# Graph network and expert layer on one core: routing in six groups of four and two of two, its steps spread over four slots, the fills of the region ends issued later

## The chip, the cores and the metric

The kernel runs on one core of one Trainium2 chip. The metric is the device time of one execution in microseconds (us), median of several runs.

## The reference

The input is 128 graphs of 128 nodes with 128 features, and one 128 x 128 adjacency matrix of whole numbers for each graph. Two layers follow one another:

```python
# graph layer, on xn = layernorm(x)
h = einsum('bnf,fu->bnu', xn, W_msg)
msg_sum = einsum('bij,biu->bju', a, h)
deg = sum(a, axis=1)
messages = where(deg > 0, msg_sum / max(deg, 1), 0)
x = x + relu(xn @ W_upd + messages + bias)

# expert layer, on xf = layernorm(x), 16384 tokens, 8 experts of width 256
probs = softmax(xf @ gate_w + gate_b)
cw = the two largest probs of a token at their experts, 0 elsewhere
y = sum over e of cw[:, e] * (gelu(xf @ W1[e] + b1[e]) @ W2[e] + b2[e])
x = x + y
```

## The kernel before, in words

**Graph stage.** A tile is four graphs (G = 4), so there are 32 tiles. Every engine runs the same loop over slots k, from -9 (STATS_AHEAD = 9) to 32, and works in slot k on different tiles: VectorE takes the statistics of x for a tile up to nine ahead (`row_statistics`, L706), ScalarE normalises tile k + 3 (`normalise`, L578), TensorE transposes tile k + 2 (`turn_xn1`, L1161), multiplies tile k + 1 by the weights (`project`, L1168) and by the adjacency (`aggregate`, L1185), and transposes and gates tile k (`turn_x2`, L1178; `gate`, L1194). VectorE's slot k begins with the degrees of tile k (`degrees`, L755), which wait for its aggregation, goes on with the mean of the messages (L775) and the output of the graph layer (L783), on which TensorE's transpose of tile k waits, and with its statistics (L792). The order of all of this is written out by hand for each engine.

**Groups.** Small steps are done for several tiles at once. NORM_GROUPS says how many tiles share the ten steps of the first norm (`first_norm`, L716), whose reciprocal root comes from ScalarE as a guess (`first_guess`, L608). ROUTE_GROUPS says how many share the nine steps of the second norm (`second_norm`, L796) and the 27 steps of routing (`route`, L833). The steps of routing run over the slots of the following group; SHARES says up to which step each of these slots goes. `routes(1)` does one step if the slot's share has one left, `routes(ROUTE)` at the slot's end does the rest. Step 17 (L904) marks each token's pair of experts (28 pairs), step 18 (L909) counts them with a scan; TensorE's `place` (L1203) waits for both, and step 23 (L930) for its product; step 26 (L943) gives each token its row in a scratch tensor in memory. Step 27 (L949) releases GpSimd, which issues for each graph of the group one indirect transfer of 128 rows into scratch (L551), 128 in all. Most steps wait by a semaphore for the one before.

**Between the stages.** Each pair of experts has a region in scratch. Behind the last row of each, 256 slots are filled with zeros (`fill`, L393, 133 KB, one for each of the 28 pairs): SP issues fills 0 to 3 (L441), ScalarE 4 to 11 (L670), both as soon as the counts are known, and GpSimd 12 to 27 (L561), behind its last scatter. VectorE works out the plan of the expert tiles (L1019 to L1089). SP loads the first weights (L461), waits for all scatters and loads rows (L454); tile t < 28 also waits for fill t.

**Expert stage.** 91 tiles of 256 rows, all of one pair of experts: VectorE normalises (L1102), TensorE transposes and does both products (L1248 to L1271), ScalarE copies and does the GELU (L675, L682), VectorE combines (L1130, L1135), and GpSimd writes the rows out by an indirect transfer (L566). Rows are loaded up to eight tiles ahead, weights up to four.

Of the kernel before, what the change touches and what calls it, by code (L numbers as in the profile page):

```python
# [14 lines left out]
GRAPHS = 128  # L15
G = 4
# [20 lines left out]
W1_ROW = 2 * H + HC  # L37


NORM_GROUPS = [1, 3] + 7 * [4]  # L40
ROUTE_GROUPS = [1, 1, 2] + 5 * [4] + 4 * [2]
SIZES = sorted(set(ROUTE_GROUPS))
MOST = 4 * G
STATS_AHEAD = 9
# [8 lines left out]
DEG = 3  # L53
ROUTE = 27

SHARES = {1: [27], 2: [18, 27], 3: [9, 18, 27], 4: [9, 18, 27, 27]}


SP_FILLS = 4
ACT_FILLS = 12  # L60

ROWS_AHEAD = 3
ROWS_RING = 8
# [9 lines left out]
def inside(k):  # L73
    return 0 <= k < TILES
# [55 lines left out]
def takes_powers(k):  # L130

    share, last = route_share(k), route_share(k - 1)
    if share and share[1] <= 9 and share[2] > ROUTE:
        return share[0]
    if last and last[1] <= 9 < last[2] <= ROUTE:
        return last[0]
    return None
# [7 lines left out]
def gnn_moe(nc, x, adj, w_msg, w_upd, gnn_bias, gate_w, gate_b, w1, b1, w2, b2, out, scratch, w1_dram):  # L145
# [5 lines left out]
    with ctx:  # L151
# [241 lines left out]
        def fill(engine, at, p):  # L393
            engine.dma_start(scratch[bass.ds(at, SLOTS)].rearrange("(q s) c -> q (s c)", s=SUB), zeros[:])\
                  .then_inc(filled[p], 16)
# [87 lines left out]
        def _(pool):  # L483
# [46 lines left out]
            for j, n in enumerate(ROUTE_GROUPS):  # L530
                for k in range(ROUTE_FIRST[j], ROUTE_FIRST[j] + n):
# [18 lines left out]
                    for g in range(G * k, G * k + G):  # L550
                        pool.indirect_dma_start(scratch, bass.IndirectOffsetOnAxis(rows_at[:, g:g + 1], 0), pay(g),  # L551
                                                None, bounds_check=NP * REGION - 1, oob_is_err=False)\
                            .then_inc(scattered, 16)

            pool.wait_ge(fill_ready, 1)
            for first_p in range(ACT_FILLS, NP, 8):
                _, at = nc.values_load_multi_w_load_instructions(
                    fill_row[0:1, first_p:first_p + 8], engines=[mybir.EngineType.Pool],
                    min_val=0, max_val=NP * REGION - SLOTS)
                for i in range(8):  # L560
                    fill(pool, at[i], first_p + i)  # L561

            for t in range(PTILES):
# [7 lines left out]
        def _(act):  # L571
# [6 lines left out]
            def normalise(k):  # L578
                act.wait_ge(ln1_step, LN1 * (group_of(NORM_FIRST, k) + 1))
                wait(act, t1_done, k - 1)  # L580
                for g in range(G):
                    at = slice(G * k + g, G * k + g + 1)
                    last = nc.scalar.activation(xn1[:, k % 2, g], xs[:, k % X_RING, g], ACT.Identity, bias=shift1[:, at],  # L583
                                                scale=rstd1[:, at])
                last.then_inc(xn1_ready, 1)

            def keep_xt1(k):
                act.wait_ge(t1_done, k + 1)
                wait(act, h_done, 2 * (k - 1))
                nc.scalar.activation(xt1[:, k % 2], ps_t1[:], ACT.Copy).then_inc(xt1_ready, 1)  # L590
# [40 lines left out]

            for k in range(-STATS_AHEAD, TILES + 1):
                powers_of = takes_powers(k)
                if inside(k + 2) and k + 2 > 0:
                    keep_xt1(k + 2)
                if powers_of is not None and not TAKES_LATE[powers_of]:
                    take_powers(powers_of)
                    take_second_power(powers_of)
                if inside(k + 1):
                    keep_h(k + 1, 0)  # L640
                    keep_h(k + 1, 1)
                if inside(k):
                    keep_xt2(k)
                if inside(k + NORM_AHEAD) and k + NORM_AHEAD > 0:
                    normalise(k + NORM_AHEAD)
                if inside(k + CAST_AHEAD):
                    cast_adj(k + CAST_AHEAD)
                if norm_ends(k) is not None:
                    first_guess(norm_ends(k))
                if k == -STATS_AHEAD:  # L650

                    normalise(0)
                    keep_xt1(0)
                if ends(ROUTE_GROUPS, k) is not None:
                    second_guess(ends(ROUTE_GROUPS, k))
                if powers_of is not None and TAKES_LATE[powers_of]:
                    take_powers(powers_of)
                    take_second_power(powers_of)
                if k == 3:
                    act.wait_ge(w1_in, 3 * 16)  # L660
                    nc.scalar.activation(w1_block[:, :, 0:H], w1_raw[:], ACT.Copy).then_inc(w1_hi_ready, 1)
# [1 line left out]
            nc.scalar.preload_act_table_set("gelu_and_others")  # L663
            act.wait_ge(fill_ready, 1)
            act.wait_ge(plan_consts, 1)
            _, at = nc.values_load_multi_w_load_instructions(
                fill_row[0:1, SP_FILLS:ACT_FILLS], engines=[mybir.EngineType.Activation],
                min_val=0, max_val=NP * REGION - SLOTS)
            for p in range(SP_FILLS, ACT_FILLS):
                fill(act, at[p - SP_FILLS], p)  # L670

            def round_xt(t):
                act.wait_ge(xt_done, t + 1)
# [12 lines left out]
            for t in range(-2, PTILES):  # L686
                if 0 <= t + 2 < PTILES:
                    round_xt(t + 2)
                if 0 <= t + 1 < PTILES:
                    gelu(t + 1, 0)  # L690
                    gelu(t + 1, 1)

        @block.vector
        def _(dve):
# [84 lines left out]
            def graph_output(k):  # L779
                dve.wait_ge(pre_ready, k + 1)  # L780
                if G * k >= EARLY:
                    dve.wait_ge(w1_stored, 16)
                nc.vector.scalar_tensor_tensor(pays(G * k, G)[:, :, 0:P], pre[:, k % 2], 0.0, xs[:, k % X_RING],  # L783
                                               ALU.max, ALU.add).then_inc(x2_ready, 1)
# [167 lines left out]
            for k in range(-STATS_AHEAD, TILES + 1):  # L952
                norm, second = norm_ends(k), ends(ROUTE_GROUPS, k)

                norm_dev, second_dev = norm_ends(k - 1), ends(ROUTE_GROUPS, k - 1)
                routed, step, behind = route_share(k) or (None, 0, 0)
                early, late = (stats_of(k) + [TILES, TILES])[:2]

                def routes(count):

                    nonlocal step
                    for _ in range(count):
                        if step < behind:
                            route(routed, step)
                            step += 1

                degrees(k, 1)
                first_norm(norm_dev, 6)
                degrees(k, 2)
                first_norm(norm_dev, 7)  # L970
                degrees(k, 3)
                row_statistics(early, 0)
                if inside(k):
                    mean_messages(k)
                first_norm(norm_dev, 8)
                row_statistics(early, 1)
                if inside(k):
                    graph_output(k)
                first_norm(norm_dev, 9)
                second_norm(second_dev, 6)  # L980
                row_statistics(early, 2)
                first_norm(norm_dev, 10)
                second_norm(second_dev, 7)
                row_statistics(early, 3)
                second_norm(second_dev, 8)
                row_statistics(late, 0)
                row_statistics(late, 1)
                output_statistics(k, 0)
                second_norm(second_dev, 9)
                row_statistics(late, 2)  # L990
                row_statistics(late, 3)
                output_statistics(k, 1)
                routes(1)
                first_norm(norm, 1)
                routes(1)
                first_norm(norm, 2)
                first_norm(norm, 3)
                routes(1)
                output_statistics(k, 2)
                routes(1)  # L1000
                first_norm(norm, 4)
                output_statistics(k, 3)
                routes(1)
                first_norm(norm, 5)
                routes(1)
                second_norm(second, 1)
                second_norm(second, 2)
                second_norm(second, 3)
                second_norm(second, 4)
                routes(1)  # L1010
                second_norm(second, 5)
                if k == 1 - STATS_AHEAD:
                    centre_weights()
                routes(ROUTE)

# [140 lines left out]
        def _(pe):  # L1156
# [60 lines left out]
                                 skip_group_check=True).then_inc(place_done, 1)  # L1217

            for k in range(-STATS_AHEAD, TILES + 1):
                if inside(k + 2):  # L1220
                    turn_xn1(k + 2)
                if inside(k + 1):
                    project(k + 1)
                if inside(k):
                    turn_x2(k)
                if inside(k + 1):
                    aggregate(k + 1)
                if inside(k):
                    gate(k)
                share = route_share(k)  # L1230
                if share and share[1] <= 18 < share[2]:
                    place(share[0])

            J = len(ROUTE_GROUPS)
# [75 lines left out]
```

## Time and profile before

| | us |
|---|---|
| runs | 607.97, 610.07, 611.03 |
| median | 610.07 |
| profiled execution | 610.77 |
| its span | 609.1 |

In the span TensorE is busy for 505.0 us (83%), VectorE 514.0 (84%), ScalarE 332.1 (55%), GpSimd 331.7 (54%). The share of an engine over the whole span mixes the graph stage, the border and the expert stage, so the profile is read by stretches: tables of stretches give the busy time of each engine in a stretch, the granted clock of TensorE as a share of 2.4 GHz, and the busy share of the DMA engines with their rate. A timeline row has start, duration, engine, line and operation, and in brackets how long the engine was idle before it and what ended that.

### The profile page before, as it was taken

Reading aid. Unit: us, or ns where it says so; the run is one execution under the profiler, and the core shown is the slowest. Engines: PE = TensorE matmul, PEld = TensorE weight load, DVE = VectorE, ACT = ScalarE, POOL = GpSimd, SP = SyncE. Lnnn points to the kernel's source line nnn. Section 1 sums busy time; section 2 is a strip of 40 time slices with the busy share of each in tenths; the row PEclk is TensorE's granted clock in tenths of the full one; section 3 lists DMA queues with packets and bytes.
Section 4 is the critical chain, followed back from the end, with each engine's and each line's share of the span. In section 5 each row is a group of like instructions: output and inputs, shape, how many; then the busy total and the mean of one; then the engine's idle time right before and its main releaser. Section 6 shows DMA issues by size and latency. Waiting matters only on the chain.

```text
span 609.1 us, 15623 instructions
## 1 busy us (share of the span) xinstructions
PE 505.0 (83%) x3810; PEld 467.5 (77%) x3810; DVE 514.0 (84%) x2176; ACT 332.1 (55%) x812; POOL 331.7 (54%) x375
## 2 busy tenths in 40 slices
PE   1858888888888884108999999999999999999992
PEld 0647666677666673008999999999999999999992
DVE  5599889989998888606988999989889989998982
ACT  4757476777775652004555555555555555555550
POOL 3024142755767777473555555555555565555554
PEclk9988799999997886557999999999999999999997
DMA  7944833444311111596776777787777787777720
GB/s 225 238 122 135 265 105 91 147 121 134 115 42 49 56 51 54 147 256 187 222 224 198 221 212 218 240 235 234 218 214 238 222 235 221 210 213 231 202 81 1
DMA packets 92200, 104.00 MB, mean 171 GB/s; under 512 B 14035, under 2 KB 63469, under 8 KB 92112
## 3 DMA queue, kind: packets, MB, share of 16 engines
q1 hardware_dynamic: 79168, 80.27, 46.4%
q0 software_dynamic: 11216, 21.44, 10.7%
q10 hardware_dynamic: 1728, 1.29, 0.9%
q8 instruction: 34, 0.56, 0.4%
q14 instruction: 54, 0.44, 0.2%
HBM read 79.90 MB, written 26.56 MB: 175 GB/s over the span
## 4 chain that ended last, share of the span: by engine, by line
DVE 64%; issue 14%; PE 9%; DVEq 4%; DMA 2%; POOL 2%; ACT 2%; POOLq 1%; ACTq 0%; SPq 0%
DVE xn L1102 8%; DVE with_low L1110 8%; DVE plus_low L1130 8%; DVE with_both L1115 7%; DVE xt_lo L1094 5%; DVE pre L775 5%; PE ps_h L1175 4%; DVE st L792 3%; DVE st L712 2%; DVE result L1135 2%; DVEq L1115 2%; DVE pay_early L783 2%; ACT xn L583 1%; POOL scratch L551 1%; DVEq L1110 1%
## 5 line engine op out<-in xcount | busy, mean ns | idle before, releaser
L566 POOL DMA_INDIRECT out<-result,out_at x182 | 183.3, 1007 | 142.4 <-DVE result L1135 112.2
L1271 PE MATMUL ps_y<-w_all,gel 128*128 x1456 | 177.0, 275 | 0.0
L1271 PEld LDWEIGHTS ps_y<-w_all,gel 128*128 128x128 f32 x1456 | 170.0, 192 | 0.0
L682 ACT ACTIVATE gel<-ps_hid,w_s 128x256 f32<-128x256 f32 x364 | 143.0, 475 | 32.4 <-PE ps_hid L1262 31.4
L551 POOL DMA_INDIRECT scratch<-pay_early,rows_at x80 | 82.0, 1025 | 105.7 <-issue 54.9
L675 ACT ACTIVATE xt_hi<-ps_xt 128x256 fp32r<-128x256 f32 x91 | 35.0, 385 | 139.7 <-PE ps_xt L1248 136.2
L1260 PE MATMUL ps_hid<-xt_hi,w_s 128*128 128x256 f32 x364 | 110.6, 304 | 0.0
L1261 PE MATMUL ps_hid<-xt_lo,w_s 128*128 128x256 f32 x364 | 102.9, 283 | 0.0
L1262 PE MATMUL ps_hid<-xt_hi,w_s 128*128 128x256 f32 x364 | 102.7, 282 | 0.0
L1115 DVE SCALAR_TENSOR_TENSOR with_both<-b_rows,pay_c,with_low 128x128 f32<-128x128 f32 x182 | 56.0, 349 | 25.9 <-DVE with_low L1110 25.9
L1175 PE MATMUL ps_h<-w_c,xt 128*128 128x256 f32 x256 | 71.8, 431 | 0.0
L1102 DVE TENSOR_SCALAR xn<-pay_c 128x128 f32<-128x128 f32 x182 | 54.2, 341 | 18.7 <-DMA pay_c<-scratch 18.7
L1261 PEld LDWEIGHTS ps_hid<-xt_lo,w_s 128*128 128x128 f32 x364 | 69.6, 191 | 0.0
L1260 PEld LDWEIGHTS ps_hid<-xt_hi,w_s 128*128 128x128 f32 x364 | 69.5, 191 | 0.0
L1262 PEld LDWEIGHTS ps_hid<-xt_hi,w_s 128*128 128x128 f32 x364 | 69.2, 190 | 0.0
L1175 PEld LDWEIGHTS ps_h<-w_c,xt 128*128 128x128 f32 x256 | 54.3, 223 | 7.8
L1248 PE MATMUL ps_xt<-ident,xn 128*128 128x128 f32 x182 | 39.1, 297 | 23.7 <-DVE xn L1102 23.6
L551 POOL DMA_INDIRECT scratch<-pay_late,rows_at x48 | 47.3, 986 | 20.2 <-issue 19.3
L1135 DVE SCALAR_TENSOR_TENSOR result<-ps_y,pay_c,plus_low 128x128 f32<-128x128 f32 x182 | 55.5, 347 | 3.2
L1110 DVE SCALAR_TENSOR_TENSOR with_low<-b_rows,pay_c 128x128 f32<-128x128 f32 x182 | 56.4, 349 | 0.1
L1130 DVE SCALAR_TENSOR_TENSOR plus_low<-ps_y,pay_c,with_both 128x128 f32<-128x128 f32 x182 | 55.0, 344 | 0.7 <-PE ps_y L1271 0.7
L583 ACT ACTIVATE xn<-xs,shift,rstd 128x128 f32<-128x128 f32 x128 | 52.4, 484 | 1.8 <-DVE shift L753 1.8
(169 smaller groups left out, 716.6 us busy)
## 6 DMA issues: line engine op xcount, KB each, us to landing
w_s<-w_dram SPq DMA_DIRECT2D x182, 257.0 KB
pay_c<-scratch SPq DMA_DIRECT2D x91, 133.0 KB
xs<-in_x SPq DMA_DIRECT2D x32, 256.0 KB, 3.5
adjs<-in_adj SPq DMA_DIRECT2D x32, 256.0 KB, 3.9
out<-result,out_at POOLq DMA_INDIRECT x182
scratch<-zeros POOLq DMA_DIRECT2D x16, 133.0 KB, 4.8
w_dram<-w_block POOLq DMA_DIRECT2D x1, 2056.0 KB, 9.3
scratch<-pay_early,rows_at POOLq DMA_INDIRECT x80
```

The source lines that it names most:

```text
L551: pool.indirect_dma_start(scratch, bass.IndirectOffsetOnAxis(rows_at[:, g:g + 1], 0), pay(g), None, bounds_check=NP * REGION - 1, oob_is_e ...
L566: pool.indirect_dma_start(out_rows, bass.IndirectOffsetOnAxis(out_at[:, t % OUT_RING, s:s + 1], 0), result[:, t % OUT_RING, s], None, boun ...
L682: last = nc.scalar.activation(gel[:, t % 2, HC * i + c], ps_hid[:, t % 2, i, c], ACT.Gelu, bias=bias[:, c:c + 1])
L1102: last = nc.vector.tensor_scalar(xn2[:, t % 2, s], held[:, s, 0:P], held[:, s, RSTD:RSTD + 1], held[:, s, SHIFT:SHIFT + 1], ALU.mult, ALU.add)
L1110: last = nc.vector.scalar_tensor_tensor(with_low[:, s], b2_rows[:, bass.ds(a * P, P)], held[:, s, W_LOW:W_LOW + 1], held[:, s, 0:P], ALU.m ...
L1115: last = nc.vector.scalar_tensor_tensor(with_both[:, t % 2, s], b2_rows[:, bass.ds(b * P, P)], held[:, s, W_HIGH:W_HIGH + 1], with_low[:, ...
L1130: last = nc.vector.scalar_tensor_tensor(plus_low[:, s], ps_y[t % 2][:, s, 0], held[:, s, W_LOW:W_LOW + 1], with_both[:, t % 2, s], ALU.mul ...
L1175: last = nc.tensor.matmul(ps_h[:, g], xt1[:, k % 2, g], w_c[:, 0:2 * P], start=True, stop=True)
L1260: nc.tensor.matmul(to, hi, xt_hi[:, t % 2], start=True, stop=False)
L1261: nc.tensor.matmul(to, hi, xt_lo[:, t % 2], start=False, stop=False)
L1262: last = nc.tensor.matmul(to, lo, xt_hi[:, t % 2], start=False, stop=True)
L1271: last = nc.tensor.matmul(ps_y[t % 2][:, s, i], gel[:, t % 2, HC * i + c, s * P:s * P + P], w2_all[:, c, bass.ds(e * P, P)], start=c == 0, ...
```

## The change

ROUTE_GROUPS goes from five fours and four twos to six fours and two twos, and a four's 27 steps are shared 7, 7, 6, 7 over four slots in place of 9, 9, 9, 0. A new function `routes_early` puts steps between the first instructions of a slot; the degrees, the norms and the statistics are reordered so that steps alternate. TensorE's `place` for shares that end between 18 and 23 moves to the next slot, behind the projection. Tile 1 gets a norm group of its own; `keep_xt1(0)` and the centring of the weights come one slot later, the projection of tile 0 and the copies of its h come ahead of the transpose of tile 1. Of the fills, SP issues three; ScalarE waits for all scatters, issues three (3 to 5) and the other eight (6 to 13) two at a time between its work on the first four expert tiles; GpSimd waits until the rows of tile 1 have landed and issues fourteen (14 to 27).

```diff
-NORM_GROUPS = [1, 3] + 7 * [4]
-ROUTE_GROUPS = [1, 1, 2] + 5 * [4] + 4 * [2]
+NORM_GROUPS = [1, 1, 2] + 7 * [4]
+ROUTE_GROUPS = [1, 1, 2] + 6 * [4] + 2 * [2]
...
-SHARES = {1: [27], 2: [18, 27], 3: [9, 18, 27], 4: [9, 18, 27, 27]}
-
-
-SP_FILLS = 4
-ACT_FILLS = 12
+SHARES = {1: [27], 2: [18, 27], 3: [9, 18, 27], 4: [7, 14, 20, 27]}
+
+
+SP_FILLS = 3
+ACT_FILLS = 14
...
             pool.wait_ge(fill_ready, 1)
-            for first_p in range(ACT_FILLS, NP, 8):
+            pool.wait_ge(rows_in[1], 16)
+            for first_p in range(ACT_FILLS, NP, 7):
...
             for k in range(-STATS_AHEAD, TILES + 1):
                 powers_of = takes_powers(k)
+                if k == -1:
+                    keep_h(0, 0)
+                    keep_h(0, 1)
...
-                if inside(k + 1):
+                if inside(k + 1) and k >= 0:
                     keep_h(k + 1, 0)
                     keep_h(k + 1, 1)
...
                 if k == -STATS_AHEAD:
-
                     normalise(0)
+                if k == 1 - STATS_AHEAD:
                     keep_xt1(0)
...
-            for p in range(SP_FILLS, ACT_FILLS):
-                fill(act, at[p - SP_FILLS], p)
+            act.wait_ge(scattered, 16 * GRAPHS)
+            for p in range(SP_FILLS, SP_FILLS + 3):
+                fill(act, fill_at[p - SP_FILLS], p)
...
                     gelu(t + 1, 0)
                     gelu(t + 1, 1)
+                for p in range(SP_FILLS + 7 + 2 * t, min(SP_FILLS + 9 + 2 * t, ACT_FILLS)):
+                    fill(act, fill_at[p - SP_FILLS], p)
...
+                def routes_early(count):
+
+                    if second_dev is None and routed is not None and ROUTE_GROUPS[routed] == 4:
+                        routes(count)
+
                 degrees(k, 1)
-                first_norm(norm_dev, 6)
+                row_statistics(early, 0)
                 degrees(k, 2)
-                first_norm(norm_dev, 7)
+                row_statistics(early, 1)
                 degrees(k, 3)
-                row_statistics(early, 0)
+                routes_early(1)
                 if inside(k):
                     mean_messages(k)
-                first_norm(norm_dev, 8)
-                row_statistics(early, 1)
+                routes_early(1)
+                first_norm(norm_dev, 6)
                 if inside(k):
                     graph_output(k)
+                second_norm(second_dev, 6)
+                first_norm(norm_dev, 7)
+                row_statistics(early, 2)
+                second_norm(second_dev, 7)
+                first_norm(norm_dev, 8)
+                routes_early(1)
+                output_statistics(k, 0)
+                second_norm(second_dev, 8)
                 first_norm(norm_dev, 9)
-                second_norm(second_dev, 6)
-                row_statistics(early, 2)
+                routes_early(1)
+                output_statistics(k, 1)
+                second_norm(second_dev, 9)
                 first_norm(norm_dev, 10)
-                second_norm(second_dev, 7)
+                routes_early(1)
                 row_statistics(early, 3)
-                second_norm(second_dev, 8)
-                row_statistics(late, 0)
-                row_statistics(late, 1)
-                output_statistics(k, 0)
-                second_norm(second_dev, 9)
-                row_statistics(late, 2)
-                row_statistics(late, 3)
-                output_statistics(k, 1)
+                routes(1)
+                for g in range(G):
+                    row_statistics(late, g)
+                output_statistics(k, 2)
                 routes(1)
                 first_norm(norm, 1)
-                routes(1)
                 first_norm(norm, 2)
                 first_norm(norm, 3)
-                routes(1)
-                output_statistics(k, 2)
+                output_statistics(k, 3)
                 routes(1)
                 first_norm(norm, 4)
-                output_statistics(k, 3)
-                routes(1)
-                first_norm(norm, 5)
-                routes(1)
                 second_norm(second, 1)
                 second_norm(second, 2)
                 second_norm(second, 3)
+                first_norm(norm, 5)
                 second_norm(second, 4)
                 routes(1)
                 second_norm(second, 5)
-                if k == 1 - STATS_AHEAD:
+                if k == 2 - STATS_AHEAD:
                     centre_weights()
                 routes(ROUTE)
...
             for k in range(-STATS_AHEAD, TILES + 1):
+
+                if k == -1:
+                    project(0)
                 if inside(k + 2):
                     turn_xn1(k + 2)
-                if inside(k + 1):
+                if inside(k + 1) and k >= 0:
                     project(k + 1)
+                last = route_share(k - 1)
+                if last and last[1] <= 18 < last[2] <= 23:
+                    place(last[0])
...
-                if share and share[1] <= 18 < share[2]:
+                if share and share[1] <= 18 and share[2] > 23:
                     place(share[0])
```

## Rows read from the trace of the kernel before

**Rows 1.** The page's head: the span.

```profile
span 609.1 us, 15623 instructions
```

**Rows 2.** Stretches: us, busy PE, PEld, DVE, ACT, POOL; clock, DMA share, GB/s.

```profile
132.20:156.70 24.50, 20.21 (x134) 16.93 (x134) 23.75 (x112) 18.33 (x43) 15.21 (x16) 1.00 0.43 128
156.70:180.90 24.20, 19.93 (x132) 16.66 (x131) 23.26 (x108) 18.06 (x43) 16.19 (x18) 1.00 0.29 89
180.90:212.20 31.30, 25.11 (x139) 20.60 (x138) 27.57 (x123) 18.79 (x47) 24.16 (x24) 0.84 0.16 51
274.40:609.10 334.70, 320.35 (x2730) 315.33 (x2730) 291.25 (x1092) 177.95 (x455) 185.74 (x187) 0.98 0.70 203
```

**Rows 3.** Timeline of VectorE: its slots 23, 24 and 28 begin.

```profile
176.57 0.15 DVE L762 TENSOR_SCALAR deg_max<-ps_agg 128x4 f32<-128x4 f32 x1
...
180.94 0.15 DVE L762 TENSOR_SCALAR deg_max<-ps_agg 128x4 f32<-128x4 f32 x1
...
212.25 0.16 DVE L762 TENSOR_SCALAR deg_max<-ps_agg 128x4 f32<-128x4 f32 x1 [0.76 <-PE ps_agg L1190]
```

**Rows 4.** Timeline of GpSimd: scatters of graphs 64, 120, 121 and 127.

```profile
177.47 0.99 POOL L551 DMA_INDIRECT scratch<-pay_early,rows_at  x1 [3.43 <-DVE pay_early L949]
...
251.31 0.97 POOL L551 DMA_INDIRECT scratch<-pay_late,rows_at  x1 [0.30 <-issue]
258.18 0.97 POOL L551 DMA_INDIRECT scratch<-pay_late,rows_at  x1 [5.89 <-issue]
...
265.85 0.97 POOL L551 DMA_INDIRECT scratch<-pay_late,rows_at  x1 [0.30 <-issue]
```

**Rows 5.** Timeline of VectorE, 137 to 152 us: starts of neighbours.

```profile
137.19 0.29 DVE L792 BATCH_NORM_STATS2 st<-pay_early 128x6 f32<-128x128 f32 x1
137.40 0.28 DVE L864 SCALAR_TENSOR_TENSOR keys<-below,rank 128x128 f32<-128x128 f32 x1
137.71 0.29 DVE L868 TENSOR_REDUCE key<-keys 128x16 f32<-128x128 f32 x1
...
151.06 0.17 DVE L935 TENSOR_TENSOR weight_gap<-weight 128x16 f32<-128x16 f32 x1
151.27 0.18 DVE L939 TENSOR_TENSOR moved<-weight_gap,swap 128x16 f32<-128x16 f32 x1
151.36 0.61 DVE L943 TENSOR_REDUCE rows_at<-placed 128x16 int32<-128x448 f32 x1
```

**Rows 6.** Timelines of TensorE and VectorE in the first 28 us.

```profile
15.29 1.11 PE L1165 MATMUL ps_t<-ident,xn 128*128 128x128 f32 x4 [5.23 <-ACT xn L583]
16.19 3.09 PE L1175 MATMUL ps_h<-w_c,xt 128*128 128x256 f32 x8
...
21.23 0.16 DVE L762 TENSOR_SCALAR deg_max<-ps_agg 128x4 f32<-128x4 f32 x1 [6.13 <-PE ps_agg L1190]
...
27.61 0.18 DVE L738 SCALAR_TENSOR_TENSOR half<-guess 128x16 f32<-128x16 f32 x1 [0.76 <-ACT guess L613]
```

**Rows 7.** Timeline of TensorE: the places' product of tiles 20 to 23.

```profile
189.79 0.90 PE L1210 MATMUL ps_place<-base,ones 1*128 1x448 bf16 x2 [2.59 <-DVE members L904]
```

**Rows 8.** The border: queues of SP and ScalarE, VectorE's first expert row, fills' landing.

```profile
250.28 1.96 SPq L394 DMA_DIRECT2D scratch<-zeros  x4
257.22 9.14 SPq L461 DMA_DIRECT2D w_s<-w_dram  x8
270.20 4.09 SPq L454 DMA_DIRECT2D pay_c<-scratch  x5
...
250.88 4.57 ACTq L394 DMA_DIRECT2D scratch<-zeros  x8
...
274.44 0.60 DVE L1102 TENSOR_SCALAR xn<-pay_c 128x128 f32<-128x128 f32 x2 [18.74 <-DMA pay_c<-scratch]
...
DMA to landing us min/median/max: 2.3/4.8/5.7
```

**Rows 9.** The stretch of the hole, columns as in rows 2.

```profile
256.00:260.00 4.00, 0.00 (x0) 0.00 (x0) 0.00 (x0) 0.00 (x0) 1.51 (x2) 0.50 0.86 191
```

**Rows 10.** The page's second part: GB/s in 40 slices of 15.2 us.

```profile
GB/s 225 238 122 135 265 105 91 147 121 134 115 42 49 56 51 54 147 256 187 222 224 198 221 212 218 240 235 234 218 214 238 222 235 221 210 213 231 202 81 1
```

More of the change, by code:

```diff
@@ L555, in _ @@
             pool.wait_ge(fill_ready, 1)
-            for first_p in range(ACT_FILLS, NP, 8):
+            pool.wait_ge(rows_in[1], 16)
+            for first_p in range(ACT_FILLS, NP, 7):
                 _, at = nc.values_load_multi_w_load_instructions(
-                    fill_row[0:1, first_p:first_p + 8], engines=[mybir.EngineType.Pool],
+                    fill_row[0:1, first_p:first_p + 7], engines=[mybir.EngineType.Pool],
                     min_val=0, max_val=NP * REGION - SLOTS)
-                for i in range(8):
+                for i in range(7):
                     fill(pool, at[i], first_p + i)
@@ L665, in _ @@
             act.wait_ge(plan_consts, 1)
-            _, at = nc.values_load_multi_w_load_instructions(
+            _, fill_at = nc.values_load_multi_w_load_instructions(
                 fill_row[0:1, SP_FILLS:ACT_FILLS], engines=[mybir.EngineType.Activation],
                 min_val=0, max_val=NP * REGION - SLOTS)
-            for p in range(SP_FILLS, ACT_FILLS):
-                fill(act, at[p - SP_FILLS], p)
+            act.wait_ge(scattered, 16 * GRAPHS)
+            for p in range(SP_FILLS, SP_FILLS + 3):
+                fill(act, fill_at[p - SP_FILLS], p)
             def round_xt(t):
```

## The prediction

> **What bounds the kernel now.** I read the page's head for the span, then the stretches by stage, then the timelines of VectorE, GpSimd and the queues at each border. The span is 609.1 us [rows 1]. From 274.4 us on, the expert stage takes 334.7 us with TensorE busy for 320.35 of them [rows 2]: nothing in the change makes that work smaller, so what is to be won lies ahead of 274.4 us.
>
> In the graph stage VectorE sets the pace: of the 24.5 us of tiles 16 to 19 it is busy 23.75, TensorE 20.21, ScalarE 18.33 [rows 2]. It stays so until VectorE's slot 24 begins, at 180.94 us. Slots 24 to 27 then take until 212.25, which is 31.3 us for four tiles instead of 24 [rows 3].
>
> Behind VectorE stands GpSimd, which issues 128 scatters of rows to scratch, one for each graph. From 177.47 us (graph 64, as soon as the group of tiles 16 to 19 has its addresses) it never catches up: graph 120 is issued at 251.31, so 56 steps took 73.84 us, 1.32 us each [rows 4]. Then comes a hole to 258.18, where 1.3 us are normal, and the last scatter starts at 265.85. The row loads go out at 270.20, and VectorE's first instruction of the expert stage starts at 274.44 after 18.74 us idle [rows 8]. So the border of the stages is set by this: when GpSimd gets the last groups, 1.32 us a graph, the hole, and 8.59 us from the last scatter to the first expert row.
>
> **The change, part by part.**
>
> *A four's 27 routing steps over four slots.* The steps stay the same; what changes is what stands between them. Where an instruction waits for the one just before it, starts lie 0.31 us apart (L864 to L868, 128 columns) or 0.21 us (L935 to L939); where the follower is independent, 0.21 us (L792 to L864) and 0.09 us (L939 to L943) [rows 5]. So every dependent pair that gets an independent instruction between it gives back 0.10 to 0.12 us. Of slots 16 to 19 I count, in the order of the code, 18 such pairs before and 6 after. With these distances the four slots after would be: first (steps 1 to 7, four of them still in a chain) 5.95 us, second (8 to 14) 4.8, third (15 to 20) 6.15, fourth (21 to 27) 6.5. TensorE is busy 20.21 us in four slots, 5.05 each [rows 2], so I put the second at 5.1. The sum is 23.7 against 24.5, a gain of 0.8 us. Bounds: nothing, if TensorE's chain is the real limit, and 1.4 us, which is 12 pairs at 0.12. There are five such periods ahead of slot 24: 4.0 us. I add 0.5 us since TensorE no longer sits at the places' product while VectorE makes its operand; that wait is 2.59 us in slot 24 [rows 7].
>
> The VectorE page of the Trainium skill (VectorE: DVE Perf Modes, section The DRAIN you can't avoid) speaks against this part: an instruction does not start until the pipe is empty, and a semaphore between two costs nothing extra, so that only the count of instructions matters. By that rule the periods stay at 24.5 us and these 4.0 us are nil. This trace shows two starts 0.09 us apart where the first lasts 0.18 us [rows 5], so the trace does not agree, and the sum goes by the rows.
>
> *The places' product a slot later.* It stands now behind the next slot's projection, and VectorE's step 23 needs it. The third slot is heavy (6.15 us), so TensorE should run ahead and have it done before step 23, some 3 us into the slot. I cost it at nothing; if this cover goes, VectorE waits up to 1 us in each of nine slots.
>
> *Six fours and two twos.* Two groups of two become one of four. Slots 24 to 27 route tiles 20 to 23 over four slots instead of two groups with a chain of 18 steps each. Neither x statistics nor norm steps are left there, so VectorE has some 20 us of work (the 23.26 us of tiles 20 to 23 [rows 2] less twelve statistics at 0.2 and ten norm steps at 0.09), and TensorE about 20.2 at 2.4 GHz; in these slots of before the mean granted clock was 0.84 of that [rows 2]. I take 22.0 us, between 20.2 and 31.3, near the lower end since both waits of the 31.3 us (the product of places, the long chain) are gone: minus 9.3 us.
>
> *The price of that.* A four is finished one slot later, so GpSimd starts tiles 16 to 19 at the end of slot 23, not 22: later by one slot, 4.4 us of before [rows 3]. And when tiles 20 to 23 come free at the end of slot 27, 48 graphs are still to go.
>
> *The start.* Tile 1 gets its own normalisation, and the projection of tile 0 stands ahead of tile 1's transpose. Now the projection begins at 16.19, after that transpose at 15.29, which waited for xn [rows 6]. After: the weights are centred behind tile 2's statistics, at about 11.3 us, so the projection runs from 11.4 to 14.4; ScalarE copies h behind normalise(1), about 16.1 to 17.2; the aggregation ends at 18.4. VectorE's slot 0 starts near 18.6 instead of 21.23. I take 2.5 us; bounds 0 and 4. In slot 1 VectorE waits 0.76 us for ScalarE's guess [rows 6]; this step moves behind the long instructions. With the shorter chains of slots 0 to 3 I take 1.3 us more.
>
> *The sum to the last scatter.* End of slot 23: 180.9 - 2.5 - 1.3 - 4.5 = 172.6 us. GpSimd needs from there 0.8 + 63 x 1.32 = 84.0 us: 256.6. End of slot 27: 172.6 + 22.0 = 194.6; from there 0.8 + 47 x 1.32 = 62.8: 257.4. The later one holds. Both paths lie within a us, so a gain in slots 24 to 27 beyond this brings nothing.
>
> *The fills.* Before, 12 fills of 133 KB go out on SP's and ScalarE's queues at 250 to 255 us, and just then lies GpSimd's hole [rows 4, 8]. From 256 to 260 us the DMA engines are busy 0.86 of the time, GpSimd issuing only two scatters [rows 9]. After, three fills go out there, some 20 us earlier, since VectorE finishes earlier; ScalarE's wait for the scatters. The hole costs 5.6 us (258.18 less 251.31 less 1.3). For three of twelve fills I take 1.2 us; bounds 0 and 5.6. Last scatter: 258.6, against 265.85: minus 7.25 us. Behind it 8.59 us follow before, in which SP's weight loads (until 266.4) and GpSimd's 16 fills share the DMA engines, a fill landing after 4.8 us (median) [rows 8]. After, the weights have long landed and GpSimd waits until the second rows are there. I take 6.8 us: minus 1.8; bounds 5 and 9.
>
> *What the fills cost where they go.* 25 fills, 3.3 MB, now move beside the first expert tiles; at 256 GB/s, the busiest slice of the border [rows 10], 13 us of all engines. The stage runs at 203 GB/s and 0.70 of the DMA engines' time [rows 2], and rows are asked for eight tiles and weights four tiles ahead, so I hide them. ScalarE issues its fills between its copies and GELUs, two a tile at 0.57 us each [rows 8], one such pair perhaps on the path: plus 1.0 us; bounds 0 and 13.
>
> Sum: -7.25 - 1.8 + 1.0 = -8.05 us. The profiled execution took 610.77 us, 0.7 above the median of 610.07: I forecast 602.0 us for the median.
>
> **The rivals.**
>
> *B, the spread gives nothing* (the rule above, or TensorE's chain as the limit). End of slot 23 at 177.1, of slot 27 at 199.1, last scatter 263.1 with 1.2 for the hole: 2.75 early; with -1.8 and +1.0: about 606.5 us. Against it: the start distances. Chance 0.08.
>
> *C, the hole stays.* If it comes from the queue that GpSimd shares with any other transfer, three fills and eight weight loads may open it as well: 4.4 us more, 606.4 us. For it: nothing in the rows says which transfer made it. Against it: the weight loads of 257 to 266 us ran beside scatters without a hole. Chance 0.12.
>
> *D, slower: the moved fills stand in the way.* Expert tile t < 28 may be loaded only when fill t has landed, and from fill 6 on ScalarE and GpSimd issue them inside the stage. If the 3.3 MB delay weights and rows in full, the first tiles lose 13 us instead of 1: 614 us. It turns slower once over 12 us are exposed, and no change from 6. Against it: 0.3 of the DMA time free. Chance 0.07.
>
> *E, better:* the hole goes entirely, the border takes 5 us, VectorE gains 1.4 us a period: 597 us. Chance 0.15.
>
> The forecast itself (A) has 0.58. The range 595 to 608 leaves D out.
>
> **How the numbers follow.** What a measurement of this kernel can tell from no change is 0.5%, 3 us: faster means below 607.0. A, E and half of B and C, which lie just at the bound: 0.83. Same, the other half: 0.10. Slower, D: 0.07.
>
> **What would show it.** Right: VectorE's slot 0 near 18.6, slots 16 to 19 in 23.7 us, slots 24 to 27 in 22, scatters one after another at 1.3 us to about 258, first expert row near 265, and 335 to 336 us behind it. Wrong: a wait of VectorE's L930 for the product of places; a hole of over 3 us between scatters; idle time of TensorE in the first ten expert tiles that ends with a weight or row load; GpSimd idle for more than 3 us between the groups of tiles 16 and 20.

## The result, and the profile after

The changed kernel takes 601.02 us (median; 600.51 to 601.18) against 610.17 for the kernel before on the same chip: ratio 0.9854, 95% interval 0.9827 to 0.9881. On another chip the same pair gave 0.9846 (0.9820 to 0.9872; run e11 below). The forecast was 602.0 us, the range 595 to 608. The profiled execution took 600.89 us with a span of 599.3, 9.8 us less than [rows 1]. The total came out close to the forecast, but several terms of the sum did not, and their errors cancelled in part.

Stretches of the changed kernel, cut at its own slots 0, 4, 8, 16, 20, 24 and 28 (columns as in [rows 2]):

```profile
17.70:48.00 30.30, 22.59 (x138) 18.94 (x138) 28.72 (x175) 20.04 (x51) 4.04 (x4) 0.89 0.62 167
48.00:72.40 24.40, 19.61 (x132) 16.77 (x132) 23.57 (x113) 19.56 (x44) 9.40 (x6) 1.00 0.79 242
...
119.70:143.40 23.70, 19.98 (x134) 16.96 (x134) 23.05 (x113) 18.32 (x42) 17.19 (x17) 1.00 0.48 142
143.40:166.80 23.40, 19.67 (x132) 16.73 (x131) 22.43 (x108) 18.30 (x42) 17.22 (x17) 1.00 0.21 65
166.80:190.20 23.40, 20.07 (x134) 17.10 (x134) 20.28 (x86) 18.32 (x41) 16.13 (x17) 1.00 0.14 48
...
260.20:599.30 339.10, 322.23 (x2730) 316.34 (x2730) 291.35 (x1092) 177.72 (x455) 190.82 (x196) 0.97 0.71 207
```

Slots 16 to 19 take 23.7 us for the 24.5 of [rows 2], slots 24 to 27 take 23.4 for 31.3, and the expert stage 339.1 for 334.7, though its work is the same. The largest gains ahead of slot 24 are in slots 4 to 7 and 12 to 15, for which the same view of the kernel before has this:

```profile
52.20:81.70 29.50, 24.51 (x136) 20.69 (x135) 25.90 (x111) 19.44 (x43) 14.27 (x12) 0.83 0.68 203
...
106.30:132.20 25.90, 21.68 (x135) 18.18 (x134) 23.88 (x112) 18.40 (x43) 17.26 (x18) 0.93 0.44 127
```

In slots 4 to 7, 29.5 us at a granted clock of 0.83 have become 24.4 us at 1.00; in slots 12 to 15, 25.9 us at 0.93 have become 23.7 at 1.00. GpSimd's scatters of graphs 64, 80, 120, 121 and 127 in the changed kernel (timeline, against [rows 4]):

```profile
166.81 0.99 POOL L551 DMA_INDIRECT scratch<-pay_early,rows_at  x1 [1.62 <-DVE pay_early L957]
...
189.92 0.97 POOL L551 DMA_INDIRECT scratch<-pay_late,rows_at  x1 [2.69 <-DVE pay_late L957]
...
241.58 0.97 POOL L551 DMA_INDIRECT scratch<-pay_late,rows_at  x1 [0.30 <-issue]
247.49 0.97 POOL L551 DMA_INDIRECT scratch<-pay_late,rows_at  x1 [4.93 <-issue]
...
255.15 0.97 POOL L551 DMA_INDIRECT scratch<-pay_late,rows_at  x1 [0.30 <-issue]
```

The group of tiles 16 to 19 is released 10.7 us earlier than in [rows 4]; there is one wait of 2.69 us for the group of tiles 20 to 23, and from there 48 scatters without a pause but one: the hole stands at the same graph, 121, and is 4.93 us long instead of 5.89. The last scatter is 10.7 us earlier (255.15 for 265.85).

Behind it, VectorE's rows of the first expert tiles that had to wait for data, and SP's queue, in which the weight loads are long over by then (against [rows 8]):

```profile
260.22 0.60 DVE L1115 TENSOR_SCALAR xn<-pay_c 128x128 f32<-128x128 f32 x2 [25.19 <-DMA pay_c<-scratch]
...
277.29 0.61 DVE L1115 TENSOR_SCALAR xn<-pay_c 128x128 f32<-128x128 f32 x2 [1.15 <-DMA pay_c<-scratch]
...
283.16 0.60 DVE L1115 TENSOR_SCALAR xn<-pay_c 128x128 f32<-128x128 f32 x2 [2.27 <-DMA pay_c<-scratch]
```

```profile
229.76 1.44 SPq L394 DMA_DIRECT2D scratch<-zeros  x3
235.39 9.28 SPq L461 DMA_DIRECT2D w_s<-w_dram  x8
257.63 5.27 SPq L454 DMA_DIRECT2D pay_c<-scratch  x5
```

From the last scatter to the first expert row pass 5.07 us (8.59 before); this stretch is called the border below. Then rows 5 and 6 come late: together 3.4 us of waiting, in a stretch where the DMA engines are full (share 1.07 and 283 GB/s from 272 to 280 us, 1.06 and 323 GB/s from 280 to 288).

So the 9.8 us are: last scatter -10.7, border -3.5, expert stage +4.4.

### The profile page after: what moved, and what is told of

Same layout as the page of the kernel before. It is cut to its first block, busy times and chain, and to the rows that moved or that the text cites. A ratio compares the mean times of both kernels' runs of the same rounds, so it can differ in the third digit from the quotient of the medians.

```text
span 599.3 us, 15583 instructions
## 1 busy us (share of the span) xinstructions
PE 497.1 (83%) x3806; PEld 461.5 (77%) x3806; DVE 504.4 (84%) x2149; ACT 331.4 (55%) x810; POOL 331.9 (55%) x373
## 4 chain that ended last, share of the span: by engine, by line
DVE 61%; issue 14%; PE 8%; DVEq 4%; POOL 4%; DMA 3%; ACT 3%; SPq 1%; POOLq 0%; ACTq 0%
DVE xn L1115 8%; DVE with_low L1123 8%; DVE plus_low L1143 8%; DVE with_both L1128 7%; DVE xt_lo L1107 4%; DVE pre L783 4%; POOL scratch L551 3%; PE ps_h L1188 3%; DVE st L800 3%; DVE st L720 3%; DVE result L1148 2%; DVE pay_early L791 2%; DVEq L1128 2%; ACT xn L585 2%; DMA pay_c<-scratch 2%
## 5 line engine op out<-in xcount | busy, mean ns | idle before, releaser
L551 POOL DMA_INDIRECT scratch<-pay_early,rows_at x80 | 83.5, 1044 | 92.2 <-issue 49.8
L1188 PE MATMUL ps_h<-w_c,xt 128*128 128x256 f32 x256 | 66.0, 404 | 1.2 <-DVE w_c L711 1.2
L551 POOL DMA_INDIRECT scratch<-pay_late,rows_at x48 | 47.3, 984 | 21.6 <-issue 17.4
L1188 PEld LDWEIGHTS ps_h<-w_c,xt 128*128 128x128 f32 x256 | 49.5, 204 | 7.7 <-ACT xt L592 1.6
```

Source lines behind the costliest of these rows:

```text
L1188: last = nc.tensor.matmul(ps_h[:, g], xt1[:, k % 2, g], w_c[:, 0:2 * P], start=True, stop=True)
```

## The experiments

All ratios are to the kernel before on the same chip, with their 95% intervals. "Released" is the first scatter of graph 64.

**e1: the groups alone.** In the kernel before:

```diff
-ROUTE_GROUPS = [1, 1, 2] + 5 * [4] + 4 * [2]
+ROUTE_GROUPS = [1, 1, 2] + 6 * [4] + 2 * [2]
```

> The kernel before with ROUTE_GROUPS of the change (six fours, two twos) and nothing else; a four's steps stay 9, 9, 9, 0. Theory 1 (GpSimd's scatters set the border, from the moment the group of tiles 16 to 19 is released): VectorE's slots 24 to 27 shrink from 31.3 us to 25 or less, but GpSimd is busy without a pause from 177 us on anyway, so the last scatter still starts at 265 to 266 us and the time stays at 609 to 611 us. Rival (VectorE's graph stage sets the border): the 6 us and more reach the end, 604 us or less.

Measured: 611.45 us, ratio 0.9984 (0.9965 to 1.0003). Slots 24 to 27 shrank:

```profile
183.70:206.70 23.00, 20.11 (x134) 16.89 (x133) 21.30 (x87) 18.02 (x41) 16.46 (x17) 1.00 0.14 48
```

23.0 us instead of 31.3, and nothing of the 8.3 us reached the end: released at 180.2, GpSimd issued on until 271.6, the hole apart. Theory 1 holds: the group sizes of the last tiles are worth nothing as long as GpSimd has its 64 scatters to issue. (The last scatter itself came later than expected, 271.6: the profiled execution was the slowest of the twelve, was released 2.7 us later than that of before and had a longer hole, 7.75 us.)

**e2 and e3: the fills alone.** e2 is the kernel before with the three `fill` blocks of the change; e3 is the changed kernel with those of before (SP 4, ScalarE 8 at once, GpSimd 16 behind its last scatter).

> The kernel before with the fills of the change (SP 3, ScalarE 3 behind the scatters and 8 in the loop, GpSimd 14 behind the rows of tile 1) and nothing else. Theory 1 (the fills only change places): border 3.5 us shorter, first expert tiles 4.4 us longer, hole between scatters unchanged at 5.9 us: 610 to 612 us. Rival (what the prediction had): the hole shrinks by 4.4 us and the first tiles lose 1 us: 604 to 605 us.

> The changed kernel with the fills of the kernel before. Theory 1: last scatter at 255 us as in the changed kernel, then 8.6 us to the first expert row and 334.7 us behind it: 599 to 601 us, within 1 us of the changed kernel. Rival (fills make the hole and the border): 3 to 6 us slower than the changed kernel, 604 to 607 us.

e2: 614.07 us, ratio 1.0039 (1.0018 to 1.0061): the moved fills make the old kernel a little slower. Border 6.96 us, but 341.7 us behind the first expert row, and the hole is there (5.05 us). e3: 599.5 us, ratio 0.9791 (0.9761 to 0.9821), on the chip of e1, e2 and e8; in its slowest execution, the profiled one, the span is 599.3 us as for the changed kernel. Last scatter 257.2, hole 6.60, border 6.75, expert stage 335.3. Both ways the new places of the fills bring nothing, and rather cost: what hole and border give (1.7 us each in the changed kernel), the stage takes back (3.8 us there, 7.0 in e2). By the ratios the changed kernel, 0.9854 and 0.9846 on two other chips, is some 0.6% slower than e3; the one interval lies clear of e3's and the other just meets it.

**e8: fills between the stores.** The changed kernel, but GpSimd's fourteen fills go behind the stores of tiles 0 to 6:

```diff
-            pool.wait_ge(rows_in[1], 16)
...
                                             oob_is_err=False).then_inc(out_stored[t % OUT_RING], 16)
+                for p in range(ACT_FILLS + 2 * t, min(ACT_FILLS + 2 * t + 2, NP)):
+                    fill(pool, fills_at[p], p)
```

> The changed kernel with GpSimd's 14 fills issued two at a time behind the stores of expert tiles 0 to 6 instead of all behind the rows of tile 1. Theory 1 (fills crowd out the loads of rows 5 and 6, which cost 3.4 us of VectorE waits): those waits go, first expert row to end 335 to 336.5 us instead of 339.1, 597.5 to 599 us. Rival (the loss comes from ScalarE's own fill issues or is in the stage anyway): 600.5 to 601.5 us as the changed kernel.

Measured: 596.53 us, ratio 0.9744 (0.9712 to 0.9775). The stage:

```profile
260.40:595.00 334.60, 320.83 (x2730) 315.20 (x2730) 291.07 (x1092) 177.54 (x455) 191.84 (x196) 0.98 0.72 210
```

334.6 us for 339.1. Of the two waits one is left, 1.06 us at 280.1. So the 4.4 us that the stage lost were almost all GpSimd's fourteen fills in a burst, not ScalarE's. Against e3, on the same chip, e8 is 3.0 us faster (596.53 for 599.5; the slowest run of e8, 598.08, is below the fastest of e3, 599.29): its hole is 4.97 us for 6.60, its border 5.34 for 6.75, and the stage loses nothing. So the move of the fills does pay, once they are spread in their new place.

**e5: no early steps.** `routes_early` does nothing:

```diff
-                    if second_dev is None and routed is not None and ROUTE_GROUPS[routed] == 4:
-                        routes(count)
+                    pass
```

> The changed kernel with routes_early doing nothing, so that a four's steps of slots two to four stand in the second half of the slot, three of them in a chain at its end. Theory 1 (start distances hold: 0.1 us for each step that has an independent neighbour): four slots take 24.2 to 24.6 us instead of 23.7, the group of tiles 16 to 19 is released 2.5 to 4.5 us later, and the time goes up by as much: 603 to 606 us beside 601. Rival (the order of independent steps is worth nothing): four slots stay at 23.7 us and the time at 600 to 602 us.

Measured: 601.65 us, ratio 0.9880 (0.9854 to 0.9906). In the profile:

```profile
96.40:120.40 24.00, 20.31 (x133) 16.76 (x132) 23.17 (x113) 18.42 (x43) 16.88 (x16) 1.00 0.47 134
168.20:190.30 22.10, 19.22 (x128) 16.25 (x127) 20.72 (x88) 17.14 (x38) 16.60 (x16) 1.00 0.14 48
```

Four slots (12 to 15 in the first row) take 24.0 us instead of 23.7, and graph 64 is released at 169.1, 2.3 us later; but since slots 24 to 27 are 1.3 us shorter (22.1 for 23.4), slot 28 begins at 190.3, as in the changed kernel (190.2), and the last scatter at 255.9. Neither theory: the spacing is worth something per period, and almost nothing at the end. The intervals of this run and of the changed kernel overlap.

The 0.3 us are not the whole worth of the early steps, since they also bring step 23 (now L938) nearer to the places' product, for which it then waits. Its rows in slots 12 to 15, in the changed kernel and in e5:

```profile
116.19 0.99 DVE L938 TENSOR_TENSOR placed<-ps_place,members 128x448 f32<-128x448 f32 x1 [0.34 <-PE ps_place L1229]
```

```profile
118.24 0.97 DVE L938 TENSOR_TENSOR placed<-ps_place,members 128x448 f32<-128x448 f32 x1
```

**e6: the places' product in the slot of step 18.**

```diff
-                last = route_share(k - 1)
-                if last and last[1] <= 18 < last[2] <= 23:
-                    place(last[0])
...
-                if share and share[1] <= 18 and share[2] > 23:
+                if share and share[1] <= 18 < share[2]:
```

> The changed kernel with the places' product issued by TensorE at the end of the slot of step 18, as before. Theory 1: TensorE waits for step 18, which now comes at two thirds of the third slot, so little is lost in fours: 0 to 0.5 us in four slots, 601 to 604 us. Rival (the later place carries the gain of the periods ahead of slot 24): four slots at 25 us or more, 606 us and up.

Measured: 600.94 us, ratio 0.9851 (0.9818 to 0.9884), the changed kernel's time, but by another way:

```profile
48.40:77.50 29.10, 23.99 (x138) 20.98 (x137) 25.56 (x111) 20.17 (x46) 9.06 (x6) 0.82 0.68 208
124.00:147.30 23.30, 19.96 (x134) 17.01 (x133) 22.87 (x112) 18.34 (x42) 17.11 (x17) 1.00 0.48 141
170.30:191.90 21.60, 18.77 (x126) 16.00 (x125) 20.12 (x86) 17.02 (x39) 16.12 (x17) 1.00 0.15 51
```

Slots 4 to 7 are back at 29.1 us, with TensorE at 1.2 GHz from 60.2 to 70.5 us. But the fours run faster than in the changed kernel, 23.3 us for 23.7, and slots 24 to 27 take 21.6 for 23.4. In the changed kernel step 23 waits for the late product, 0.22 to 0.40 us in the fours before slot 24 and most in slot 27; here it waits in none:

```profile
186.72 0.99 DVE L938 TENSOR_TENSOR placed<-ps_place,members 128x448 f32<-128x448 f32 x1 [1.67 <-PE ps_place L1229]
```

What happens in slots 4 to 7, first here and then in the changed kernel: GpSimd's subtraction (L536), the VectorE instruction that lasts until it ends, and TensorE's transpose behind that.

```profile
53.21 4.73 DVE L872 SCALAR_TENSOR_TENSOR keys<-below,rank 128x64 f32<-128x64 f32 x1
53.64 4.21 POOL L536 TENSOR_TENSOR w_block<-w_raw,w_block 128x2048 fp32r<-128x2048 f32 x1
61.06 1.12 PE L1195 MATMUL ps_t<-ident,pay_early 128*128 128x128 f32 x4 [3.33 <-DVE pay_early L791]
```

```profile
54.09 4.19 POOL L536 TENSOR_TENSOR w_block<-w_raw,w_block 128x2048 fp32r<-128x2048 f32 x1
55.49 3.35 DVE L791 SCALAR_TENSOR_TENSOR pay_early<-pre,xs 128x512 f32<-128x512 f32 x1
58.90 0.66 PE L1195 MATMUL ps_t<-ident,pay_early 128*128 128x128 f32 x4 [2.47 <-DVE pay_early L791]
```

**e7: the start as before** (norm groups 1 and 3, `project(0)` behind `turn_xn1(1)`, weights centred a slot earlier).

> The changed kernel with the start of the kernel before (norm groups 1 and 3, projection of tile 0 behind the transpose of tile 1, weights centred a slot earlier). Theory 1 (what the start gains goes on to the release of tiles 16 to 19 and so to the end): VectorE's slot 0 at 21 us instead of 17.7, group released and last scatter 3 to 3.5 us later, time 3 to 3.5 us longer. Rival (the early slots wait for something else, such as the transfers in, and absorb it): under 1 us.

Measured: 604.46 us, ratio 0.9914 (0.9896 to 0.9932): 0.6 to 0.7% slower than the changed kernel, some 4 us. VectorE's slot 0 begins at 21.7, release at 170.7, 3.9 us later, last scatter at 259.0. The start passes through to the end whole.

**e9: weights behind the scatters.** SP waits for all scatters before its first weight loads, so that no transfer but the scatters is in flight at the hole.

> The changed kernel with SP's first eight weight loads behind the last scatter, so that from 232 us on no transfer but the scatters is in flight. Theory T (traffic of SP's or ScalarE's queue makes the hole at graph 121): no hole over 1 us, last scatter 4.6 us earlier. Theory N (the hole belongs to a number of indirect transfers issued, 120 or 121): the hole stays at graph 121; its length may change. The time is longer at the border by the weight loads, 3 to 8 us.

One execution: 606.28 us.

```profile
243.54 0.97 POOL L550 DMA_INDIRECT scratch<-pay_late,rows_at  x1 [0.30 <-issue]
247.72 0.97 POOL L550 DMA_INDIRECT scratch<-pay_late,rows_at  x1 [3.20 <-issue]
```

The hole is still at graph 121, 3.20 us long. So this traffic does not make it. Beside traffic it is longer: 3.20 us with none (in one execution), 4.93 with the weight loads, 5.89 with twelve fills [rows 4].

**e4: eight transfers more** into a second scratch tensor, behind the scatters of tile 3; and **e12: 24 small memsets** there instead, on top of e10.

> The changed kernel with eight indirect transfers more on GpSimd, of graphs 0 to 7 into a second scratch tensor, behind the scatters of tile 3, where GpSimd waits 12 us anyway. It does more than the reference asks; the output is the same. Theory N (the hole comes after a fixed number of indirect transfers): it moves to the scatter of graph 113. Theory P (it belongs to the place in the work, such as the plan being made or the group of tiles 28 to 31): it stays at graph 121. The time stays within 1 us of the changed kernel.

> The kernel of e10 with 24 small memsets on GpSimd behind the scatters of tile 3, where it waits 12 us anyway: no transfer more, only instructions. Theory L (the hole belongs to a position in GpSimd's instructions: e4, with eight transfers more ahead of it, had none between its last 48 scatters): the hole leaves graph 121, last scatter at 247 to 248 us instead of 251.5, ratio to before 0.963 to 0.966. Theory Q (it belongs to the transfers issued, and e4's eight moved it to a place where it doesn't show): the hole stays at graph 121 with 5 us, ratio 0.968 to 0.972 as e10.

e4, one execution: 598.28 us, with no hole: from graph 80 on, all starts lie 1.27 to 1.45 us apart, and the last scatter starts at 250.4, 4.7 us earlier than in the changed kernel. It did not appear at graph 113 either. e12: 592.33 us, ratio 0.9710 (0.9684 to 0.9736), hole at graph 121 as in e10:

```profile
238.75 0.97 POOL L552 DMA_INDIRECT scratch<-pay_late,rows_at  x1 [0.30 <-issue]
244.09 0.97 POOL L552 DMA_INDIRECT scratch<-pay_late,rows_at  x1 [4.36 <-issue]
```

So these instructions alone don't move it, and the transfers did in the one execution there is, but not by their plain number. What it is stays open.

**e10 and e11: the best of both.** e10 is e8 with the product late only for the first three groups:

```diff
-                if last and last[1] <= 18 < last[2] <= 23:
+                if last and last[1] <= 18 < last[2] <= 23 and last[0] < 3:
...
-                if share and share[1] <= 18 and share[2] > 23:
+                if share and share[1] <= 18 < share[2] and (share[2] > 23 or share[0] >= 3):
```

> The kernel of e8 (stores and fills alternate) with the places' product a slot later only for the first three groups and in the slot of step 18 for all others. Theory (step 23 waits for the product in fours, 0.4 us each, and 1.8 us in slot 27; the low clock at 60 us comes from the early group): tiles 16 to 19 released at 165 us instead of 166.8, slot 28 at 187 instead of 190.2, last scatter at 252, 2.5 to 3.5 us faster than e8: ratio 0.969 to 0.971 of before. Rival (the low clock comes back in slots 6 to 11): 3 us slower than e8.

> The changed kernel itself, beside e10 on the same chip, so that e3, e8 and e10 can be set against it: ratio to before 0.983 to 0.988, as measured.

e10: 593.0 us, ratio 0.9703 (0.9677 to 0.9730); e11, the changed kernel on the same chip: 601.83 us, 0.9846 (0.9820 to 0.9872). Slots 4 to 7 keep 24.4 us, the rest is as in e6:

```profile
118.80:142.10 23.30, 19.97 (x134) 16.98 (x134) 22.87 (x112) 18.34 (x42) 17.12 (x16) 1.00 0.48 140
165.10:186.70 21.60, 18.78 (x127) 16.00 (x124) 20.15 (x86) 17.03 (x39) 16.12 (x17) 1.00 0.15 51
```

Release at 165.1, last scatter at 251.5, as expected. e10 beats both kernels.

## Why the prediction was right, and where it was not

**What bounds the kernel.** Right: the end follows GpSimd's scatters. e1 shows it from one side (8.3 us of VectorE time gained behind the release, nothing at the end), e7 from the other (3.9 us at the start, about 4 us at the end).

**The spread.** The four slots came out at 23.7 us, the number of the sum, but by two errors that cancel. The first is the size of the gain: where step 23 has nothing to wait for, they take 23.3 us (e6), 1.2 us less than before, and not 0.8; the prediction's bound of 1.4 was nearer. Of this the early steps give 0.7 to 0.8 (24.0 to 24.1 us without them in e5, 23.3 with them in e6, and step 23 waits in neither), and the new shares together with the reordered norms and statistics 0.4 to 0.5 (from 24.5); no run parts these two. The second is step 23's wait for the places' product, costed at nothing: it takes 0.4 us back in each four by e6, and 1.67 us in slot 27.

The Trainium skill (VectorE: DVE Perf Modes, The DRAIN you can't avoid) has the next operation start only when the pipe is empty, from which the prediction drew that order would be worth nothing. Order is worth something here, 24.0 us against 23.3, and the time of rival B, 606.5 us, did not come out. The same section adds that a next operation which is not held starts earlier, and with that the 0.09 us between two starts in [rows 5] agree.

**The places' product.** Here I put the gain in the wrong place. I gave the later product 0.5 us over all periods. In slots 4 to 7 alone it is worth 4.7 us (24.4 us with it, 29.1 without, e6), since TensorE stays at 2.4 GHz there. In e6 TensorE stood waiting 3.33 us for VectorE, which GpSimd's subtraction held up, and was at 1.2 GHz from 60.2 to 70.5 us; in the changed kernel it waited 2.47 us and the clock stayed; in the kernel before it was at 1.2 GHz from 59.6 to 63.0 and 66.4 to 73.2. The ten profiles with the late product in the early groups have 24.3 or 24.4 us in slots 4 to 7, the four with the product in the old slot (before, e1, e2, e6) 29.1 to 30.3. How the product's place decides which VectorE instruction the subtraction meets was not shown.

This mis-sized step is most of why slot 24 began at 166.8 and not at 172.6. The start gives 1.0 us of the 5.8; slots 0 to 3 take 0.6 back (0.7 gained where the sum had 1.3); the five periods gained 10.0 where the sum had 4.5: 5.2 in slots 4 to 7, 2.2 in slots 12 to 15, and 0.8 to 1.0 in each of the others. In slots 12 to 15 the clock too had been low before (0.93) and is not now. That is not the product's place, for e6 has 23.2 us there; which part of the change does it no run shows.

**Slots 24 to 27.** 23.4 us for the forecast 22.0; the difference is step 23's wait in slot 27 (21.6 us in e6). Slot 28 began at 190.2 (forecast 194.6). GpSimd had run dry 2.7 us before it got tiles 20 to 23, so the end of slot 27 holds and not the first release, as the sum had it.

**The start.** 3.5 us for 2.5; e7 has 3.9. The profiles with the old start (before, e1, e2, e7) have slot 0 anywhere from 20.3 to 22.5 us, those with the new one from 17.7 to 18.6.

**The fills.** The step that failed. I took the hole for a result of the fills and cut it by 4.4 us; it stayed at graph 121 and lost 1.0. Rival C had this right in its effect, but not in its reason, for e9 has the hole with an empty queue. The border gained 3.5 us instead of 1.8; the moved fills give 1.7 of it (5.07 us, and 6.75 with the old ones in e3), and where the rest comes from is not shown. The stage lost 4.4 us instead of 1.0: rival D's mechanism at a third of its price. Net of the three, forecast -5.2 us, measured -0.1, and the fills alone (e2) make it 0.39% slower. e8 shows what was missing, the spacing of GpSimd's fourteen.

That the total came out is luck in part. The missing 5 us were made up by slots 4 to 7 above all. And of the signs of being wrong that the prediction names, three are there: L938 waits for the product of places, the hole is over 3 us, and TensorE stands idle behind late rows (busy 5.78 of the 8 us from 280 to 288).

## What to carry to other kernels

Before an engine's work is made shorter, find the queue behind it that is already full and ask when it gets its first piece of the full stretch: only what moves that moment counts (e1 against e7). Transfers that are moved off a border must be paced in their new place; a burst of fourteen cost 4.4 us and the same fourteen two at a time nothing that shows (e8). A step that comes out at its forecast may hide two errors: undo its parts one at a time, and look in each run whether a wait has come or gone with the part (e5 and e6). A pause in a queue that coincides with other traffic is not yet caused by it: see whether it stays when that traffic is gone, before it is counted as a gain.

## What was not expected of the hardware

GpSimd's scatters pause once, between graphs 120 and 121, in every kernel here but e4: 3.20 us with nothing else in flight (e9), 4.0 to 5.1 beside weight loads, 5.9 to 7.8 where twelve fills were issued ahead of it (before, e3, e1). With 24 memsets ahead it is still there (e12), with eight transfers ahead it was gone (e4, one execution). In the kernel before it looked like the fills' doing.

While GpSimd's subtraction of 4.2 us ran, one VectorE instruction did not end before it: L864 took 4.64 us for about 0.2 in the kernel before, L872 (the same step) 4.73 in e6, L791 3.35 us for 0.69 in the changed kernel. What this hold did to the time hung on TensorE's clock behind it, 2.4 GHz or 1.2.
